# Rows stored column by column, and the second layer's VectorE work laced, in a four-layer graph network

### What does this kernel compute?

```python
def _hgt_layer(x, ...):
    ...
    k_e = kt[edge_type, src]
    v_e = vt[edge_type, src]
    att = (q[dst] * k_e).sum(-1) * mu[edge_type] / np.sqrt(DH)
    alpha = _segment_softmax(att, dst, n)
    agg = jax.ops.segment_sum(v_e * alpha[..., None], dst, num_segments=n).reshape(n, H * DH)
    ...
```

### What does the change do?

The store of a chunk's rows becomes one DMA a column, in all sweeps (SJ = 1, so SN = 16 a chunk). In the second layer the q chain of the next chunk is laced, step by step, with the other VectorE work of the present chunk and of the one before it; ScalarE copies the V part of the gathered rows into VT, slot index innermost, and the weighting reads VT. PROD gets two buffers, and the single chain semaphore becomes one for each kind of step. Left out below: waits on `stored` in GpSimd and in the plain sweep, which count 16 * SN for each chunk; `load`, whose wait becomes `(c - 1) * CK` with q_ok now counting steps; and `logits`, which loses its dots branch.

```diff
--- before.py
+++ after.py
@@ -20,6 +20,8 @@
 CK = 16
 NCK = EC // CK
 GR = 4
+SJ = 1
+SN = CK // SJ
 QH = 8
 BIG = 1.0e30
 RW = 4
@@ -627,9 +629,11 @@
         init = s.sem("init")
         if dots:
             qx_ok = [s.sem(f"qx_ok{b}") for b in (0, 1)]
-            q_ok = s.sem("q_ok")
+            q_ok, prod_ok, red_ok, l_ok, m_ok, z_ok, turned_v = (
+                s.sem(x) for x in ("q_ok", "prod_ok", "red_ok", "l_ok", "m_ok", "z_ok", "turned_v"))
+            VT = s.sb("VT", [P, 2, D, CK])
             QX = s.sb("QX", [P, 2, CK, D])
-            PROD = s.sb("PROD", [P, QH, D])
+            PROD = s.sb("PROD", [P, 2, QH, D])
         else:
             RXs = G[:, 0:2, :, :].rearrange("p r c w -> p (r c w)")[:, 0:EC * H].rearrange("p (c h) -> p c h", h=H)
             RE = s.sb("RE", [P, H, EC])
@@ -696,9 +700,10 @@
                 if dots and c + 2 < NCK:
                     load(c + 2)
                 sp.wait_ge(rowed, c + 1)
-                sp.dma_start(rows_out[:, c * CK:(c + 1) * CK, :], ROW[:, c % 2, :, :]).then_inc(stored[c % 2], 16)
+                for j in range(0, CK, SJ):
+                    sp.dma_start(rows_out[:, c * CK + j:c * CK + j + SJ, :], ROW[:, c % 2, j:j + SJ, :]).then_inc(stored[c % 2], 16)
             for b in (0, 1):
-                sp.wait_ge(stored[b], 16 * (NCK // 2))
+                sp.wait_ge(stored[b], 16 * SN * (NCK // 2))
 
         @block.scalar
         def _(act):
@@ -710,6 +715,12 @@
                 act.activation(FL[:, c % 2, :, 1:CK + 1],
                                g.FNEG[:, k, c * CK:(c + 1) * CK].rearrange("p (o c) -> p o c", o=1).to_broadcast([P, H, CK]),
                                ACT.Copy).then_inc(flagged, 1)
+
+            def turn_values(c):
+                act.wait_ge(gathered[c % GR], 16 * CK * (c // GR + 1))
+                if c >= 2:
+                    act.wait_ge(used, c - 1)
+                act.activation(VT[:, c % 2, :, :], G[:, c % GR, :, voff:voff + D].rearrange("p c w -> p w c"), ACT.Copy).then_inc(turned_v, 1)
 
             def powers(c):
                 act.wait_ge(shifted, c + 1)
@@ -724,7 +735,7 @@
             def rows_of(c):
                 act.wait_ge(summed, c + 1)
                 if c >= 2:
-                    act.wait_ge(stored[c % 2], 16 * (c // 2))
+                    act.wait_ge(stored[c % 2], 16 * SN * (c // 2))
                 act.activation(ROW[:, c % 2, :, D + H:RO], M[:, c % 2, :, 1:CK + 1].rearrange("p h c -> p c h"), ACT.Copy)
                 act.activation(ROW[:, c % 2, :, 0:D + H], X[:, c % 2, :, :, 1:CK + 1].rearrange("p h d c -> p c (h d)"),
                                ACT.Copy).then_inc(rowed, 1)
@@ -733,6 +744,8 @@
             for c in range(NCK):
                 if c + 1 < NCK:
                     flags(c + 1)
+                if dots:
+                    turn_values(c)
                 powers(c)
                 if c >= 1:
                     rows_of(c - 1)
@@ -758,34 +771,90 @@
                 v.wait_ge(reach, 1)
             v.sem_inc(init, 1)
 
-            def dot_products(c):
-                lg = L[:, :, 1:CK + 1].rearrange("p h c -> p c h")
-                v.wait_ge(qx_ok[c % 2], 16 * (c // 2 + 1))
-                for u in range(CK // QH):
-                    for j in range(QH):
-                        x = u * QH + j
-                        link(v.scalar_tensor_tensor(out=QS[:, j, :], in0=QS[:, j - 1 if j else QH - 1, :],
-                                                    scalar=g.KEEP[:, k, c * CK + x:c * CK + x + 1], in1=QX[:, c % 2, x, :],
-                                                    op0=ALU.mult, op1=ALU.add))
-                    if u == 0:
-                        v.wait_ge(gathered[c % GR], 16 * CK * (c // GR + 1))
-                    link(v.tensor_tensor(PROD[:, :, :], G[:, c % GR, u * QH:(u + 1) * QH, 0:D], QS[:, :, :], ALU.mult))
-                    o = v.tensor_reduce(lg[:, u * QH:(u + 1) * QH, :], PROD[:, :, :].rearrange("p c (h d) -> p c h d", h=H),
-                                        AX.X, ALU.add)
-                o.then_inc(q_ok, 1)
-                v.wait_ge(q_ok, c + 1)
+            def query(c, x):
+                n = c * CK + x
+                j = x % QH
+                if x == 0:
+                    v.wait_ge(qx_ok[c % 2], 16 * (c // 2 + 1))
+                if n:
+                    v.wait_ge(q_ok, n)
+                if n and j == 0:
+                    v.wait_ge(prod_ok, n // QH)
+                v.scalar_tensor_tensor(out=QS[:, j, :], in0=QS[:, j - 1 if j else QH - 1, :], scalar=g.KEEP[:, k, n:n + 1],
+                                       in1=QX[:, c % 2, x, :], op0=ALU.mult, op1=ALU.add).then_inc(q_ok, 1)
+
+            def multiply(c, u):
+                v.wait_ge(gathered[c % GR], 16 * CK * (c // GR + 1))
+                v.wait_ge(q_ok, c * CK + (u + 1) * QH)
+                v.tensor_tensor(PROD[:, u, :, :], G[:, c % GR, u * QH:(u + 1) * QH, 0:D], QS[:, :, :], ALU.mult).then_inc(prod_ok, 1)
+
+            def reduce(c, u):
+                v.wait_ge(prod_ok, 2 * c + u + 1)
+                v.tensor_reduce(L[:, :, 1 + u * QH:1 + (u + 1) * QH].rearrange("p h c -> p c h"),
+                                PROD[:, u, :, :].rearrange("p c (h d) -> p c h d", h=H), AX.X, ALU.add).then_inc(red_ok, 1)
+
+            def last_maximum(c):
+                if c >= 1:
+                    v.wait_ge(m_ok, c)
+                v.tensor_copy(L[:, :, 0:1], M[:, 1 - c % 2, :, CK:CK + 1]).then_inc(l_ok, 1)
+
+            def maximum(c):
+                b = c % 2
+                v.wait_ge(l_ok, c + 1)
+                v.wait_ge(red_ok, 2 * c + 2)
+                v.wait_ge(flagged, c + 1)
+                if c >= 2:
+                    v.wait_ge(rowed, c - 1)
+                v.tensor_tensor_scan(M[:, b, :, :].rearrange("p h c -> p (h c)"), FL[:, b, :, :].rearrange("p h c -> p (h c)"),
+                                     L[:, :, :].rearrange("p h c -> p (h c)"), -BIG, ALU.add, ALU.max).then_inc(m_ok, 1)
+
+            def shift(c):
+                b = c % 2
+                v.wait_ge(m_ok, c + 1)
+                if c >= 2:
+                    v.wait_ge(powered, c - 1)
+                v.tensor_tensor(DW[:, b, :, 1:CK + 1], L[:, :, 1:CK + 1], M[:, b, :, 1:CK + 1], ALU.subtract)
+
+            def fall(c):
+                b = c % 2
+                v.tensor_tensor(Z[:, b, :, 1:CK + 1], M[:, b, :, 0:CK], M[:, b, :, 1:CK + 1], ALU.subtract).then_inc(z_ok, 1)
+
+            def cut(c):
+                b = c % 2
+                v.wait_ge(z_ok, c + 1)
+                v.tensor_tensor(Z[:, b, :, 1:CK + 1], Z[:, b, :, 1:CK + 1], FL[:, b, :, 1:CK + 1], ALU.add).then_inc(shifted, 1)
+
+            def weigh(c):
+                b = c % 2
+                v.wait_ge(powered, c + 1)
+                v.wait_ge(turned_v, c + 1)
+                if c >= 2:
+                    v.wait_ge(rowed, c - 1)
+                v.tensor_tensor(X[:, b, :, 0:HD, 1:CK + 1], VT[:, b, :, :].rearrange("p (h d) c -> p h d c", h=H),
+                                W[:, :, :].rearrange("p h (o c) -> p h o c", o=1).to_broadcast([P, H, HD, CK]),
+                                ALU.mult).then_inc(used, 1)
+
+            def add_up(c):
+                b = c % 2
+                v.wait_ge(used, c + 1)
+                if c >= 1:
+                    v.wait_ge(carried, c)
+                v.tensor_tensor_scan(X[:, b, :, :, :].rearrange("p h d c -> p (h d c)"),
+                                     AF[:, :, :, :].rearrange("p h d c -> p (h d c)"),
+                                     X[:, b, :, :, :].rearrange("p h d c -> p (h d c)"), 0.0, ALU.mult, ALU.add).then_inc(summed, 1)
+
+            def carry(c):
+                v.wait_ge(summed, c + 1)
+                v.tensor_copy(X[:, 1 - c % 2, :, :, 0:1], X[:, c % 2, :, :, CK:CK + 1]).then_inc(carried, 1)
...
-            for c in range(NCK + 1):
-                if c < NCK:
-                    logits(c)
-                if c >= 1:
-                    sums(c - 1)
+            between = {0: (last_maximum, 0), 1: (maximum, 0), 2: (shift, 0), 3: (fall, 0), 4: (cut, 0),
+                       5: (weigh, -1), 6: (add_up, -1), 7: (carry, -1)}
+            for c in range(-1, NCK + 1 if dots else -1):
+                for x in range(CK):
+                    if c + 1 < NCK:
+                        query(c + 1, x)
+                        if x == QH - 1:
+                            multiply(c + 1, 0)
+                    if x in between:
+                        step, back = between[x]
+                        if 0 <= c + back < NCK:
+                            step(c + back)
+                if c + 1 < NCK:
+                    multiply(c + 1, 1)
+                    reduce(c + 1, 0)
+                    reduce(c + 1, 1)
+
+            if not dots:
+                for c in range(NCK + 1):
+                    if c < NCK:
+                        logits(c)
+                    if c >= 1:
+                        sums(c - 1)
 
```

(11 more changed lines are left out.)

### What did one profiled run look like?

The page is one execution under the profiler, slowest core; times in us unless marked ns, Lnnn a source line. Parts: engine busy times, 40 slices in busy tenths (PEclk is TensorE's granted clock), DMA queues, the critical chain, the costliest instruction groups (busy, mean ns, idle before and its releaser), DMA issues. The chain is left out here.

```text
span 12293.4 us, 72582 instructions
## 1 busy us (share of the span) xinstructions
PE 2811.6 (23%) x17706; PEld 2336.6 (19%) x17706; DVE 6521.2 (53%) x11434; ACT 2322.8 (19%) x2872; POOL 6849.8 (56%) x7190
## 2 busy tenths in 40 slices
PE   2666456643000000008400007600005000000005
PEld 1555355542000000006300006400004000000004
DVE  7555665551555255553299963199965322332234
ACT  0111011111333133312123311123321000000001
POOL 0777457763777577730377720277740677567750
PEclk9999999999999999999755556855555555555555
DMA  0500000001333133311266521256620233233320
GB/s 13 194 2 2 1 2 2 2 14 41 110 110 114 51 107 113 112 54 65 100 211 207 201 69 49 90 199 208 207 99 26 93 107 104 69 98 108 104 70 11
DMA packets 423530, 1086.29 MB, mean 88 GB/s; under 512 B 177025, under 2 KB 232950, under 8 KB 365270
## 3 DMA queue, kind: packets, MB, share of 16 engines
q0 software_dynamic: 255936, 474.70, 14.6%
q1 hardware_dynamic: 154870, 603.85, 13.1%
q10 hardware_dynamic: 12576, 6.42, 0.2%
HBM read 597.08 MB, written 487.39 MB: 88 GB/s over the span
## 5 line engine op out<-in xcount | busy, mean ns | idle before, releaser
L483 POOL DMA_INDIRECT slots<-plc_rec,plc_idx x1664 | 1643.3, 988 | 970.9 <-issue 527.6
L666 POOL DMA_INDIRECT l_swp_G<-table,KVI x1664 | 1574.4, 946 | 561.6 <-issue 503.3
L884 POOL DMA_INDIRECT l2s_G<-table,OTHI x832 | 784.9, 943 | 657.3 <-POOLq L54 404.0
L884 POOL DMA_INDIRECT l3s_G<-table,OTHI x832 | 786.2, 945 | 352.3 <-issue 253.2
L666 POOL DMA_INDIRECT l0i_swp_G<-table,OTHI x832 | 785.1, 944 | 274.9 <-issue 253.2
L666 POOL DMA_INDIRECT l0o_swp_G<-table,OTHI x832 | 785.0, 944 | 274.9 <-issue 253.3
L456 PE MATMUL plc_pr<-plc_seen,plc_otf 128*128 128x49 f32 x3328 | 872.1, 417 | 284.6 <-DVE plc_seen L397 284.6
L456 PEld LDWEIGHTS plc_pr<-plc_seen,plc_otf 128*128 128x128 f32 x3328 | 842.0, 325 | 308.9 <-issue 308.8
L599 POOL DMA_INDIRECT queries<-QQ,STARTI x98 | 93.9, 958 | 1200.7 <-PEq L51 1171.5
L767 DVE SCALAR_TENSOR_TENSOR l_swp_QS<-l_swp_QS,KEEP,l_swp_QX 128x128 f32<-128x128 f32 x1664 | 596.1, 358 | 62.0 <-DMA l_swp_QX<-queries 10.0
L470 ACT ACTIVATE plc_otb<-plc_pt 128x1024 bf16<-128x1024 bf16 x208 | 212.8, 1023 | 1976.3 <-PE plc_pt L429 1976.3
(11 more groups left out here) (509 smaller groups left out, 11218.3 us busy)
## 6 DMA issues: line engine op xcount, KB each, us to landing
sums<-l_swp_ROW SPq DMA_DIRECT2D x104, 1088.0 KB, 5.3
l_swp_QX<-queries SPq DMA_DIRECT2D x104, 1024.0 KB, 7.8
sums<-l0i_swp_ROW SPq DMA_DIRECT2D x52, 1088.0 KB, 4.3
sums<-l0o_swp_ROW SPq DMA_DIRECT2D x52, 1088.0 KB, 4.3
queries<-plc_zrow SPq DMA_DIRECT2D x33, 1664.0 KB
sums<-l3s_ROW SPq DMA_DIRECT2D x52, 1032.0 KB, 4.4
sums<-l2s_ROW SPq DMA_DIRECT2D x52, 1024.0 KB, 4.4
table<-l_kv_row SPq DMA_DIRECT2D x98, 512.0 KB, 2.6
```

Source lines behind the costliest of these rows:

```text
L483: pool.indirect_dma_start(out=slots, out_offset=bass.IndirectOffsetOnAxis(ap=idx[:, b, j:j + 1], axis=0), in_=rec[:, b, j, :], in_offset=N ...
L666: pool.indirect_dma_start(out=G[:, c % GR, j, :], out_offset=None, in_=table, in_offset=bass.IndirectOffsetOnAxis(ap=index[:, c * CK + j:c ...
L884: pool.indirect_dma_start(out=G[:, c % GR, j, :], out_offset=None, in_=table, in_offset=bass.IndirectOffsetOnAxis(ap=g.OTHI[:, k, c * CK + ...
```

### How long did it take before?

| what | value |
|---|---|
| median of 3 runs | 12244.81 us (12243.65 to 12370.32) |
| profiled execution, its own time | 12295.1 us |
| profiled execution, its span | 12293.4 us |
| busy: GpSimd (POOL) | 6849.8 us, 56% |
| busy: VectorE (DVE) | 6521.2 us, 53% |
| busy: TensorE | 2811.6 us, 23% |
| busy: ScalarE (ACT) | 2322.8 us, 19% |
| second layer: product of half a chunk (L772); five small steps of the logits (L789 to L799) | 1.22 us; 1.1 us in all |
| second layer: VectorE's wait for ScalarE at the weighting, all 104 chunks | 5.0 us |

### Did it help?

Run time went up by 9.7%.

The changed kernel took 13489.08 us (median of 10 runs, 13422.16 to 13549.44) against 12309.95 us before (10 runs, 12243.65 to 12371.03). The ratio is 1.0971, 95% interval 1.0928 to 1.1015: slower by nearly 10%. The profiled execution took 13464.87 us, with a span of 13463.2 us.

A forecast was written before the change was run, and what follows sets the result against it. The prediction took a closed loop through SyncE's queue to bound the second layer: 6.5 + 5.5 + 6.5 + 13.5 = 32 us a chunk against 20.96, 11 us x 102 = about 1,120 us more; 13,360 us, range 12,930 to 13,800.

The forecast's parts named there:

- The ring: Second layer: carry, row copy, stores, q-row load and q chain wait on each other, 32 us a chunk against 20.96.
- The sum: Second-layer sweeps: 11 us more in each of 102 chunks, about 1,120 us, giving 13,360 us in all.
- load landed to carry's end, VectorE: Second-layer chunk: chain steps 3.1, small steps and half product 2.3, weighting, scan and carry perhaps 8.1; 13.5 us together.
- carry's end to first store, ScalarE: Second-layer chunk: from the end of the carry to the store of finished rows, 6.5 us.
- sixteen stores issued: SyncE's queue, second layer: sixteen column stores at about 0.35 us of issue each, 5.5 us a chunk.
- load's issue to the chain: Second layer: landing of the q-row load, estimated 6.5 us, against 7.8 us behind one large store.
- the ring with undivided stores: Second layer, no cost of splitting: 6.5 + 0.4 + 7.8 + 13.5 = 28.2 us a chunk, plus 740 us.
- The bound on the gain: Second layer: 16 gathers take 20.0 us of GpSimd, so at most 0.96 us a chunk, 100 us, comes back.
- The way to the other side: Second layer: q rows land within the preceding round's second half; gather's rate, 12,145 us; faster by over 1%: chance 0.04.

### Why was the prediction right?

**The ring was the cause.** The forecast was that the load of q rows, which stands in SyncE's queue behind the wait for finished rows and their stores, would now be needed one chunk sooner than it can leave, closing a loop through VectorE, ScalarE, SyncE and the DMA, of some 32 us a chunk. After the change a second-layer chunk took 31.85 us, before 20.79, and VectorE waited 1447.2 us for q rows where it had waited 10.0. With nothing changed but that load put one chunk earlier in SyncE's queue, the wait fell to 9.0 us, the chunk to 19.7 us and the whole kernel to 12288.56 us, 0.9937 of the time before in the same series (12357.72 us; 0.9891 to 0.9982).

**The sum.** The forecast was 11 us more in each of 102 chunks, about 1,120 us, and 13,360 us in all, range 12,930 to 13,800. Measured from first to last carry, 1129 us more in the two sweeps, and 13489.08 us. The forecast started from a median of 12244.81 us, while the kernel before has 12309.95 us over all ten runs; that is 65 us of the 129 us between forecast and median. Another 30 us are a cost that the forecast put at nothing: it let the column stores hide in the four sweeps outside the second layer. Inside them they do, but behind each of the six sweeps (two in the first layer, one in each of the two runs of the second, one each in the third and fourth) GpSimd's next gather waits for the last chunk's sixteen stores and starts about 5 us later (13.7 us after the start of the last row copy where it was 8.7).

**The terms.** That the sum came out so close (32 us forecast, 32.54 in the chunk measured here, 31.85 in the mean) is partly luck, because two errors cancelled:

| term of the ring | forecast, us | measured, us |
|---|---|---|
| load landed to carry's end, VectorE | 13.5 | 11.42 |
| carry's end to first store, ScalarE | 6.5 | 6.52 |
| sixteen stores issued | 5.5 | 7.86 |
| load's issue to the chain | 6.5 | 6.74 |

VectorE's part was taken too long. The weighting with turned V rows takes 2.28 us where it took 3.60, more than the 0.7 us allowed for it; and lacing saves time on VectorE: laced with one another, six chain steps and the five small steps of the logits take 2.29 us, where they were added up to 3.4. The stores were taken too cheap, because 0.32 us, the issue of one large store, was carried over with a small gap to the column stores: their median issue in this layer is 0.44 us and the longest 0.86. The 6.5 us for the load was an estimate that no row gave; it measured 6.74.

**What the splitting costs by itself.** The forecast was 28.2 us for the ring with undivided stores. With one store a chunk put back and all else kept, the chunk took 26.0 us and the kernel 12829.61 us, so the ring alone is nearly half of the loss and the splitting, inside the ring, the other. Put into the kernel before by themselves, the column stores moved its median by 1.0024 (0.9998 to 1.005); by the traces they cost it some 91 us, 62 in the second layer's sweeps and 29 behind all six. So the early use of q rows behind an unmoved load is harmful by itself, and the column stores cost much only inside the ring that it closes.

**The bound on the gain.** At most 0.96 us a chunk, 100 us in all, could come back, because 16 gathers take 20.0 us of GpSimd. With the load put one chunk earlier, and so the ring open, the two sweeps took 99 us less than before, counted from VectorE's first instruction in each to the last carry, and VectorE waited 268.7 us for gathers where it had waited 42.9. The 30 us behind the sweeps go off that again, and 12357.72 - 12288.56 = 69 us were left. So the work that was saved on VectorE turned into waiting for GpSimd, as forecast; it was real, but not on the path.

**The way to the other side.** That q rows might land within the second half of the preceding round did not happen: the load leaves 14.4 us after the carry (6831.30 - 6816.92), when that half round, 6.5 us long, is over.

### What carries over to other kernels?

When a consumer is moved earlier in a software pipeline, its load has to be moved with it: look in the issuing queue for what the load stands behind, and follow that back to see whether it ends in the consumer itself. Count the distance in chunks; the same ring, with column stores, cost 21.4 us a chunk where it ran over two chunks, 0.6 us more than before, and 31.8 where it ran over one. A transfer split in many is paid again where a stage ends and the next waits for its last part, here 5 us a sweep. And what the engine that sets the pace of a stage saves is worth no more than the gap to the next one, here 1 us a chunk between VectorE and GpSimd.

### What did the runs show of the hardware?

Splitting a store does not slow the DMA engines as much as its packets suggest: the queue of SyncE's DMAs moved 154,870 packets in 13.1% of 16 engines' span before (0.131 x 12293.4 = 1610 us) and 828,790 in 14.2% after (0.142 x 13463.2 = 1912 us), 5.4 times as many in 1.19 times the time. The line of that queue, before and then after (packets, MB, share):

```profile
q1 hardware_dynamic: 154870, 603.85, 13.1%
```

```profile
q1 hardware_dynamic: 828790, 604.15, 14.2%
```

The cost is in SyncE's issue: 0.32 us for the store of a whole chunk, 7.81 us for its sixteen columns, though each column lands in 2.9 us.

The Trainium skill, DMA: Bandwidth & Descriptors, section "Issuing engines are not separate DMA queues", holds that the time an engine spends on issuing is usually small beside the DMA itself. For one column store this trace agrees, 0.44 us of issue against 2.9 us to landing; but sixteen in a row hold SyncE's queue for 7.81 us, more than the 5.3 us in which the undivided store of before lands, and the load behind them waits as long.

The weighting of 2048 products took 3.60 us reading V from gathered rows, 256 floats apart from one product to the next, and 2.28 us from the turned copy; ScalarE's turning itself takes 3.65 us a chunk, in time in which it had been idle. The Trainium skill, SBUF — State Buffer, section "Door 1: The DMA port swizzle", says that each access that crosses to another 16-byte line of SBUF pays a penalty; the trace agrees in direction, 1.32 us over 2048 elements.

Stretches of the same matrix products take one of two times. Three such stretches stand ahead of, between and behind the second-layer sweeps. In each, 294 products of one line of the kernel took 279 or 422 ns in the mean, and the stretch was 60 to 67 us longer with the slower ones. The lines of these products in the first stretch, from the execution of before and from that of the kernel with both the load of q rows put one chunk earlier and one store a chunk:

```profile
L1125 PE MATMUL l1i_pb<-l1i_w,l1i_xt 128*128 128x128 f32 x294 | 41.8, 279 | 0.0
```

```profile
L1214 PE MATMUL l1i_pb<-l1i_w,l1i_xt 128*128 128x128 f32 x294 | 73.2, 422 | 0.0
```

The second and third stretches were slow in the execution of before, the first and third in that of after, all three with the load put one chunk earlier, and only the first with both edits. Executions of one kernel lie on levels some 65 us apart (before: about 12244, 12310 and 12370 us), as one slow stretch more or less would make them; that this is the reason is not shown, for only one execution of each kernel has a trace.

The granted clock in the profile's rows does not tell which it will be. The first stretch, from the end of the sweep ahead of it to the start of the second layer's, before, after, and with both edits (window, length, busy time and instructions of PE, PEld, DVE, ACT, POOL, granted clock, DMA share, GB/s):

```profile
5345.50:6058.40 712.90, 388.53 (x2168) 286.67 (x2168) 237.43 (x530) 121.10 (x348) 97.04 (x102) 0.91 0.16 56
```

```profile
5353.60:6131.50 777.90, 454.37 (x2168) 340.22 (x2168) 237.46 (x531) 121.19 (x348) 97.03 (x102) 0.68 0.15 52
```

```profile
5345.20:6122.90 777.70, 454.45 (x2168) 340.29 (x2168) 237.58 (x531) 121.15 (x348) 97.05 (x102) 0.95 0.15 52
```

The first two alone would make it the clock: 712.9 us at a mean of 0.91, 777.9 us at 0.68, after first-layer sweeps at 1.00 (2.4 GHz) and at 0.50 (1.2 GHz). But the third took 777.7 us at 0.95, after sweeps at 1.00. What sets the pace of these products stays open. The change touches none of them; such a shift is larger than many a change worth making, and is seen only if stages are compared, not totals.
